# One pool of eight PSUM banks, and fuller rows and columns for small matmuls, in a two-layer decoder

**Profile.** The page is one execution under the profiler, slowest core; times in us unless marked ns, Lnnn a source line. Parts: engine busy times, 40 slices in busy tenths (PEclk is TensorE's granted clock), DMA queues, the critical chain, the costliest instruction groups (busy, mean ns, idle before and its releaser), DMA issues.

```text
span 418.8 us, 13646 instructions; the slowest of 8 cores (405.8 to 418.8 us)
## 1 busy us (share of the span) xinstructions
PE 364.2 (87%) x5346; PEld 288.1 (69%) x5346; DVE 256.7 (61%) x675; ACT 276.2 (66%) x719; POOL 241.2 (58%) x480
## 2 busy tenths in 40 slices
PE   4997998797988997889678988899999899779995
PEld 2866666565777776769567776588666578558874
DVE  1534387865367758663844457566255997898671
ACT  2343528347874767666678798867879985679433
POOL 3760065688679488864888755604022204876875
PEclk9995699989895589756769889659989999779999
DMA  7224001101000030100101000000000000000001
GB/s 170 86 98 161 3 1 40 37 5 37 2 5 2 2 78 3 38 2 3 29 12 39 4 3 2 2 1 2 2 2 0 4 2 3 0 1 2 9 8 38
DMA packets 11095, 9.80 MB, mean 23 GB/s; under 512 B 1145, under 2 KB 10441, under 8 KB 10906
## 3 DMA queue, kind: packets, MB, share of 16 engines
q1 hardware_dynamic: 11034, 8.94, 7.7%
HBM read 5.29 MB, written 0.52 MB: 14 GB/s over the span
## 4 chain that ended last, share of the span: by engine, by line
PE 52%; DVE 20%; ACT 13%; issue 7%; POOL 6%; DMA 1%; POOLq 0%; SPq 0%; ACTq 0%; DVEq 0%
PE psM L955 8%; PE psS L835 4%; PE psM L940 3%; PE psM L997 3%; PE psM L859 3%; PE psM L973 3%; DVE rmax L1389 2%; PE psM L819 2%; PE psM L743 2%; ACT arena L1220 2%; DVE slab L1394 2%; DVE psS L1387 2%; PE psM L988 2%; ACT slab L1129 2%; PE psM L845 2%
## 5 line engine op out<-in xcount | busy, mean ns | idle before, releaser
L1648 POOL TENSOR_SCALAR rstd<-mv 128x1 f32<-128x1 f32 x56 | 12.5, 223 | 72.7 <-DVE mv L1408 69.8
L955 PE MATMUL psM<-arena 128*64 128x64 bf16 x1920 | 46.6, 217 | 8.5 <-issue 2.9
L955 PEld LDWEIGHTS psM<-arena 128*64 128x64 bf16 x1920 | 43.8, 132 | 12.9 <-issue 12.0
L1220 ACT ACTIVATE arena<-psM 128x512 bf16<-128x512 f32 x80 | 44.2, 598 | 9.2 <-PE psM L940 8.7
L835 PE MATMUL psS<-slab 128*64 128x256 f32 x320 | 46.7, 437 | 2.7 <-ACT slab L1141 2.7
L1226 ACT COPY slab<-psM 128x320 f32<-128x320 f32 x64 | 26.6, 435 | 21.9 <-PE psM L955 21.0
L940 PE MATMUL psM<-arena,spread 81*128 81x128 f16 x320 | 30.7, 248 | 6.8 <-ACT arena L1220 2.8
L835 PEld LDWEIGHTS psS<-slab 128*64 128x64 f32 x320 | 24.1, 154 | 16.1 <-issue 8.4
L1172 ACT ACTIVATE x<-hbuf,mv,rstd 128x128 f32<-128x128 f32 x48 | 23.8, 502 | 16.5 <-POOL mv L1653 16.1
L1649 POOL TENSOR_TENSOR rstd<-rstd,mhalf 128x1 f32<-128x1 f32 x56 | 31.8, 567 | 4.7
L1696 POOL TENSOR_TENSOR arena<-slab,hbuf 128x640 f32<-128x640 f32 x16 | 24.3, 1541 | 13.0 <-ACT slab L1226 13.0
(11 more groups left out here) (241 smaller groups left out, 950.8 us busy)
## 6 DMA issues: line engine op xcount, KB each, us to landing
arena<-arena SPq DMA_DIRECT2D x16, 96.0 KB
arena<-arena SPq DMA_DIRECT2D x16, 94.5 KB
pack<-in_pack SPq DMA_DIRECT2D x1, 1378.0 KB, 7.0
pack<-in_pack SPq DMA_DIRECT2D x1, 969.0 KB, 5.1
pack<-in_pack SPq DMA_DIRECT2D x1, 568.5 KB, 4.3
x<-in_x SPq DMA_DIRECT2D x1, 512.0 KB, 4.2
slab<-in_ctx SPq DMA_DIRECT2D x1, 512.0 KB, 6.0
out<-x SPq DMA_DIRECT2D x8, 64.0 KB, 1.5
```

Of the source, the lines that this page charges most:

```text
L955: mm = pe.matmul(ps[b * S:(b + 1) * S, k * 64:(k + 1) * 64], onehot[t][:, n % 4 * NK + k, b * S:(b + 1) * S], rhs, start=(part == 0), stop ...
L1220: act.activation(onehot[t][:, at:at + 4, :].rearrange("p n q -> p (n q)"), ps, ACT.Relu).then_inc(did[f"g0_hot{u}"], 1)
```

**Old kernel.**

- median of 3 runs: 416.88 us
- the profiled execution: 420.57 us, span of its slowest core (core 4) 418.8 us
- spans of the cores in it: 405.8 to 418.8 us
- granted TensorE clock, mean of a core: 0.849 (core 4) to 0.899 (core 3)
- busy on core 4: PE / PEld: 364.2 (87%) / 288.1 us (69%)
- busy on core 4: DVE / ACT / POOL: 256.7 (61%) / 276.2 (66%) / 241.2 us (58%)
- chain that ended last: PE 52%, DVE 20%, ACT 13%, issue 7%, POOL 6%

**Task.**

```python
# 128 sequences of 64 tokens, width 128; cores split the sequences, 16 each = 8 tiles of 128 tokens
# layer 0, self attention (16 heads of 8), with relative terms on queries and keys
scores = einsum('bhqd,bhkd->bhqk', q, k)
pos_emb = dist_emb[pos_l - pos_r + M - 1]
rel_q = einsum('bhld,lrd->bhlr', q, pos_emb)
rel_k = einsum('bhrd,lrd->bhlr', k, pos_emb)
probs = softmax((scores + rel_q + rel_k) / sqrt(D)); ctx = probs @ v
h = ctx @ Wo + bo + hidden_states          # then a layer norm
...
# layer 0, cross attention: 5 sampled positions for each query and head, linear interpolation of K and V
# layer 0, experts: routing over 8 experts by cosine with centroids, top 2, softmax
masked = where(logits >= thresh, logits, -inf); gates = softmax(masked)
# y = sum_e gates[e] * (gelu(x @ w1[e] + b1[e]) @ w2[e] + b2[e])
...
# layer 1, self attention with a latent: kv = x @ Wkv_down.T (64 wide), 8 heads of 32
# layer 1, cross attention: 16 heads of 8, with a mask; layer 1, experts: 8 dense experts, top 2
# each of the six sub-layers is followed by x = layernorm(x + sublayer(x))
```

**Patch.** The two kinds of slots become one pool of eight banks: an M step takes any open bank (one whose neighbour is taken already is preferred), an S step an even bank with the one behind it. All rounds of relative products take four single banks, and the scores of the eight-head attention (`a1_s`) take one bank, not two. The small matmuls change shape: relative products contract 32 rows instead of 16; the two matmuls that read the transposed gates contract 128 rows instead of 8, the rows above 8 being zeros that GpSimd writes (`gates_cols`, a 128x128 memset for each tile in `norm_of_x`); and probabilities times values, in the 16-head attentions, multiply a pair of heads with the values of two pairs (36 columns instead of 18), of which the reader takes the first half. `DEFER`, `LEAD` and `WINDOW` get other values, so the order of steps on each engine is another one throughout.

```diff
@@ -32,7 +32,7 @@
 NEG = -1e9 * float(D8) ** 0.5
 EPS_LN = 1e-5
 UNITS = 512
-M_SLOTS, S_SLOTS = 4, 2
+BANKS = 8
 G_SLOTS = 3
 V_SLOTS = 4
@@ -87,7 +87,7 @@
                   ("a2_qk", PE, ["a2_xTc"], "M a2_qk"), ("a2_kbd", ACTE, ["a2_qk"])]
     v_needs = {"a0": [], "a1": ["a1_latc"], "a2": ["a0_norm", "c_xTc"]}[l]
     steps += [(f"{l}_v", PE, v_needs, f"M {l}_v"), (f"{l}_vc", ACTE if wide else DVE, [f"{l}_v"]),
-              (f"{l}_s", PE, [f"{l}_kbd"] + (["a0_qm"] if l == "a0" else []), *([] if l == "a0" else [f"S {l}_s"])),
+              (f"{l}_s", PE, [f"{l}_kbd"] + (["a0_qm"] if l == "a0" else []), *([] if l == "a0" else ["M a1_s" if wide else "S a2_s"])),
               (f"{l}_shift", DVE, [f"{l}_s"]),
               *([("a0_sub", POOL, ["a0_shift"])] if l == "a0" else []),
               (f"{l}_exp", ACTE, ["a0_sub" if l == "a0" else f"{l}_shift"]),
@@ -153,12 +153,9 @@
 ]
 
 
-def round_slots(n):
-
-    return ("S ra", "S rb") if n % 2 == 0 else ("M r0", "M r1", "M r2", "M r3")
-
-
-SIGNALS = {"r0": 2, "r1": 2, "r2": 2, "r3": 2, "ra": 4, "rb": 4}
+PV_PAIRS = {"a0": 2, "a1": 1, "a2": 2}
+ROUND_BANKS = ("M r0", "M r1", "M r2", "M r3")
+SIGNALS = {"r0": 2, "r1": 2, "r2": 2, "r3": 2}
 OWN_K, OWN_Q = range(0, 2 * HALVES, 2), range(1, 2 * HALVES, 2)
...
@@ -332,7 +330,7 @@
     table = None
     done, missing = {}, {k: len(v[2]) for k, v in steps.items()}
     ready = {k: ARRIVES.get(k[0], 0) for k in steps if not missing[k]}
-    held = {"M": [[] for _ in range(M_SLOTS)], "S": [[] for _ in range(S_SLOTS)]}
+    held = [[] for _ in range(BANKS)]
 
     def freed(uses):
         if not uses:
@@ -342,8 +340,10 @@
 
     while ready:
         best = None
-        open_slots = {kind: sorted((freed(uses), n) for n, uses in enumerate(slots) if freed(uses) is not None)
-                      for kind, slots in held.items()}
+        open_at = {n: freed(uses) for n, uses in enumerate(held) if freed(uses) is not None}
+        open_slots = {"M": sorted((at, n) for n, at in open_at.items()),
+                      "S": sorted((max(open_at[n], open_at[n + 1]), n) for n in range(0, BANKS, 2)
+                                  if n in open_at and n + 1 in open_at)}
         kept_for = {steps[k][3][0][0]: rank[k] for k in ready
                     if k[0] in FIRST and len(open_slots[steps[k][3][0][0]]) < len(steps[k][3])}
         for k, at in ready.items():
@@ -363,9 +363,13 @@
         engine, cost, _, takes = steps[k]
         order[engine].append(k)
         if takes:
-            slots = [n for at, n in open_slots[takes[0][0]] if at <= start][-len(takes):]
-            for (kind, use), n in zip(takes, slots):
-                held[kind][n].append((use, k[1]))
+            slots = [n for at, n in open_slots[takes[0][0]] if at <= start]
+            if takes[0][0] == "M":
+                slots.sort(key=lambda n: n ^ 1 not in open_at)
+            for (kind, use), n in zip(takes, slots[-len(takes):]):
+                held[n].append((use, k[1]))
+                if kind == "S":
+                    held[n + 1].append((use, k[1]))
         if engine == ACTE and k[0] in TABLE_OF and TABLE_OF[k[0]] != table:
             table, cost = TABLE_OF[k[0]], cost + TABLE_LOAD
         end = start + cost
@@ -383,42 +387,42 @@
 
 TABLE_OF = {"f0_gelu": "gelu"} | {f"{l}_exp": "exp" for l in ("a0", "g0", "f0", "a1", "a2", "f1")}
 TABLE_LOAD = 1380
-WINDOW = 126
-LEAD = 1951
+WINDOW = 0
+LEAD = 3234
 FIRST = {"r": 2500}
 DEFER = {
-    "p_xT": -12317, "p_xTc": -163, "p_sq": 5294, "p_sqc": 2366, "p_sk": -1752, "p_skc": 10296, "p_sel": -13303,
...
+    "p_xT": -25, "p_xTc": -24359, "p_sq": -18839, "p_sqc": 8838, "p_sk": -30000, "p_skc": -5841, "p_sel": -625,
...
 }
@@ -440,12 +444,14 @@
             seen[name] = seen.get(name, 0) + 1
     count_at = {k: r + 1 for ranks in rank.values() for k, r in ranks.items()}
     slot_of = {}
-    for kind, slots in held.items():
-        for n, uses in enumerate(slots):
-            signals = 0
-            for before, use in zip([None] + uses, uses):
+    for n, uses in enumerate(held):
+        signals = 0
+        for before, use in zip([None] + uses, uses):
+            if use in slot_of:
+                slot_of[use][2].append(before)
+            else:
                 signals += SIGNALS.get(use[0], 1)
-                slot_of[use] = (kind, n, signals, before)
+                slot_of[use] = (n, signals, [before])
 
     tok = lambda a: a.rearrange("b s d -> (b s) d").rearrange("(t p) d -> t p d", p=P)
     x_t, ctx_t, out_t = tok(A["x"]), tok(A["ctx"]), tok(out)
@@ -457,14 +463,12 @@
         def sem(name):
             return ctx.enter_context(nc.semaphore(name))
 
-        psS = ctx.enter_context(nc.psum_tensor("psS", [P, S_SLOTS, 2 * UNITS], F32))
-        psM = ctx.enter_context(nc.psum_tensor("psM", [P, M_SLOTS, UNITS], F32))
+        banks = ctx.enter_context(nc.psum_tensor("banks", [P, BANKS, UNITS], F32))
 
 
         did = {name: sem(name) for name in dict.fromkeys(n for e in (DVE, ACTE, POOL) for n, _ in order[e])}
         did["rt"] = sem("rt")
-        m_full = [sem(f"m_full{i}") for i in range(M_SLOTS)]
-        s_full = [sem(f"s_full{i}") for i in range(S_SLOTS)]
+        bank_full = [sem(f"bank_full{i}") for i in range(BANKS)]
         dve_step, pool_step = sem("dve_step"), sem("pool_step")
         x_loaded, c_loaded, masks_loaded, spread_loaded = (sem(n) for n in ("x_loaded", "c_loaded", "masks_loaded", "spread_loaded"))
         pack_loaded = [sem(f"pack_loaded{n}") for n in range(len(PACKS))]
@@ -473,7 +477,7 @@
         out_stored = sem("out_stored")
 
 
-        W, packs = {}, []
+        W, whole, packs = {}, {}, []
         for n, pack in enumerate(PACKS):
             tile, at = sb(f"pack{n}", [P, sum(w for name, _, w in pack if name != "emb_rows")]), 0
             packs.append(tile)
@@ -481,6 +485,7 @@
                 if name == "emb_rows":
                     continue
                 W[name] = tile[0:rows, at:at + width]
+                whole[name] = tile[:, at:at + width]
                 at += width
         spread_w = sb("spread", [81, 20 * P], F16)
         mask_bs = sb("mask_bs", [B, S], I32)
@@ -528,6 +533,7 @@
         kbd_wide = [w.rearrange("p (t b h r) -> p t b h r", t=2, b=2, h=4) for w in work]
         probsT = [w.rearrange("p (n q) -> p n q", n=HP) for w in work]
         hT = [w[:, 512:1024] for w in work]
+        gates_cols = [slab[:, t, 2048:2048 + P] for t in range(TILES)]
         gated_in = [w.rearrange("p (e d) -> p e d", e=E) for w in probs]
         gated_T = [w.rearrange("p (e q) -> p e q", e=E) for w in work]
@@ -589,26 +595,23 @@
 
         def filled(name, i):
 
-            kind, s, n, _ = slot_of[(name, i)]
-            return (m_full if kind == "M" else s_full)[s], n
-
-        def emptied(name, i):
-
-            kind, s, _, before = slot_of[(name, i)]
+            bank, n, _ = slot_of[(name, i)]
+            return bank_full[bank], n
+
+        def emptied(name, i, half=0):
+
+            before = slot_of[(name, i)][2][half]
             return done(READ_BY[before[0]], before[1]) if before else (filled(name, i)[0], 0)
 
         def slot(name, i):
-            kind, s, _, _ = slot_of[(name, i)]
-            return psM[:, s, :] if kind == "M" else psS[:, s, :]
-
-        def round_use(n, j):
-            uses = round_slots(n)
-            return uses[j * len(uses) // GROUPS][2:]
+            bank, _, before = slot_of[(name, i)]
+            return banks[:, bank:bank + len(before), :].rearrange("p b n -> p (b n)")
+
+        def round_use(j):
+            return ROUND_BANKS[j][2:]
 
         def round_bank(n, j):
-
-            at = j % (GROUPS // len(round_slots(n)))
-            return slot(round_use(n, j), n)[:, at * UNITS:(at + 1) * UNITS]
+            return slot(round_use(j), n)
 
         def weights(eng, n, seen={}):
@@ -731,25 +734,25 @@
                     pe.wait_ge(*done("p_emb", w))
                     for u in range(GROUPS):
                         pe.wait_ge(*done(("p_sqc", "p_skc")[w], u))
-                    uses = [use[2:] for use in round_slots(n)]
-                    for use in uses:
-                        pe.wait_ge(*emptied(use, n))
+                    for j in range(GROUPS):
+                        pe.wait_ge(*emptied(round_use(j), n))
                     for i in range(CH):
                         for p, r in on_partition_halves():
                             for j in range(GROUPS):
                                 a = CH * g + i
                                 at = SPAN * j + a
-                                rows = slice(32 * j, 32 * j + K16)
+                                rows = slice(32 * j, 32 * j + 32)
                                 mm = pe.matmul(round_bank(n, j)[r, i * P:(i + 1) * P], emb[w][rows, p, S - 1 - at:2 * S - 1 - at],
                                                (queries, keys)[w][rows, a], start=True, stop=True)
                                 if i == CH - 1:
```

(61 more changed lines are left out.)

**After the run.** The kernel now needs 5.4% less time.

The changed kernel takes 395.51 us (median of 4 runs, 393.10 to 396.06) against 418.29 us (415.72 to 420.36) for the kernel before on the same chip: a ratio of 0.9456, 95% interval 0.9361 to 0.9550. That is 5.4% faster; the forecast was 407 us with 393 to 418 as its range, so the way was right and the size was not. Some executions of a program on all eight cores take a little longer, with the cores of one die at a lower clock; the ratios leave these out, the medians do not.

The account below looks back on a forecast made before the run. The prediction took TensorE, not running at full clock, to bound the kernel. From 416.9 us, minus 7 for the clock, plus 2 for wider value products and minus 5 for waits gave 407 us, range 393 to 418 us.

Parts of the forecast that it names:

- What bounds the kernel: TensorE bounds most of the length, matmuls busy for 364.2 of 418.8 us, but its clock is at half in places.
- The clock term: On the slowest core, fuller matmuls and a denser order together raise the clock by 0.02 to 0.03: minus 7 us.
- Its price: Between cores 4 and 6 of the kernel before, 0.01 of clock goes with about 2.8 us.
- the other two terms: Wider value products at plus 2 us, and TensorE's shorter waits at minus 5 us.
- The rows it pointed at: Core 4's clock at half in 30 to 40 us, while the small relative products run, and in 130 to 140 us.
- The wider columns: Value products with 36 moving columns cost some 4 ns more each, over 512 of them: plus 2 us.
- Fewer waits: Pool and new order cut TensorE's idle time, the 3.2 us two-bank wait and other short waits: minus 5 us.

**Why the way was right and the size was wrong.**

**What bounds the kernel: right.** It was argued that TensorE sets the time and loses it to half clock rather than to work. The changed kernel runs the same 5346 matmuls, and the mean of its cores' busy time fell from 355.6 to 326.1 us, while that of VectorE, ScalarE and GpSimd stayed within 4 us on the slowest core. In the changed kernel TensorE holds less of the chain that ended last, 30% and not 52%, so the next gain of clock may be worth less; that was not tried.

**The main cause.** The gain is TensorE's clock. Matmul time spent at 1.2 GHz fell from 93.7 to 31.7 us (mean of the cores), and half of that difference, what it is worth by estimate, is 31.0 us. Work at full speed by the same estimate rose by 1.5 us (308.8 to 310.3) and the time without matmuls by 4.4 us (57.8 to 62.2): -31.0 + 1.5 + 4.4 = -25.1, which is the mean span's way from 413.4 to 388.3 us. The Trainium skill, "TensorE: Matmul & The Clock Gate", Terms, puts the price of throttling at the throttled time times one less the ratio; by that, an estimate, the 103.1 us at half clock before and the 40.3 us after are 31.4 us apart. The trace agrees nearly: the same matmuls were busy for 29.5 us less. It does not agree for every matmul: the relative products lost 9.1 us of half clock and only 0.6 us of busy time, the scores 10.3 and 5.0 us.

**The clock term was mis-sized: this is the step that failed.** The prediction took a rise of 0.02 to 0.03 on the slowest core, worth minus 7 us, without a row behind the size. On the slowest cores of the two profiled executions the clock went from 0.849 to 0.942, a rise of 0.093, and on the mean of the cores from 0.875 to 0.948, a rise of 0.073; half of the matmul time at half clock that went is 31 us. Its price, 2.8 us for 0.01 of clock, read off two cores of the kernel before, was low too: 31.0 us for 0.073 are 4.3. With 2.8 and the mean rise, 20 us, the sum comes to 394 us with the other two terms as forecast, but that would be luck: the clock gave 11 us more than the 20, and the rest of the account, minus 3 us in the forecast, came out at plus 6. It had not asked how much half clock there was to win: 103 us on the mean core.

**Where the clock came from: two sources.** With only the fuller shapes in the kernel before, it took 410.20 us, ratio 0.9760 (0.9684 to 0.9835), at a clock of 0.923. With only the new order and the pool, all three shapes put back, it took 405.77 us, ratio 0.9615 (0.9512 to 0.9718), at 0.911. Each brings busy time at half clock from 93.7 to under 59 us. The shares of the order and of the pool in the second are not told apart. The prediction named both but could not size either.

**The rows it pointed at were the wrong ones.** It showed the relative products at half clock as the first evidence. Putting only those back at 16 rows gave a clock of 0.931 and, within some 3 us, the same time, a ratio of 0.9457 against 0.9456: they start 31 ns apart at the lower level and 30 ns at the upper. The shapes that pay are the other two. On the chip where all three shapes put back gave a ratio of 0.9615 (401.11 to 407.92 us), with the relative products alone put back the kernel took 395.15 to 399.21 us. Singly the two are not clear of the noise: 18 columns for the value products alone gave a ratio of 0.9517, 8 rows for the gates alone 0.9541, against 0.9456.

**The wider columns: too dear, by 2 us.** It forecast plus 2 us for 36 columns instead of 18 in the products of probabilities and values. One of them does last longer, 227 ns instead of 212, but they overlap: as a group they are busy for 21.8 us with 18 and with 36 columns, all else as in the changed kernel.

**Fewer waits: wrong in sign.** It took 5 us off TensorE's idle time for the pool and the new order. The 3.2 us wait for a two-bank slot did go, but the time without matmuls rose by 4.4 us, with a new 6.4 us wait ahead of the transpose of the gates of one tile. A wait of 5.5 to 6.7 us there stands in every kernel with the pool, also with the old ranks, and in none with the old slots. The pool and the ranks only hold the time without matmuls where it was: with the pool and the old ranks it was 83.0 us and the kernel took 422.24 us; with the old slots and the new ranks it was 80.4 us and the kernel took 437.31 us (ratio 1.0425, 1.0307 to 1.0543). As a pair, on top of the new shapes, they are worth 13 to 15 us (410.20 to 395.51 us, ratios 0.9760 to 0.9456).

**What stays open.** Why this order of steps keeps the clock up is not shown. Part of it is thin stretches: in the kernel before, the clock fell 103 times on the 8 cores (the first and last 10 us left out), and in the 5 us ahead of a fall matmuls were busy for 74% of the time, over all time at full clock 86%; in the changed kernel it fell 46 times, at 55% against 86%. But 30 of the 103 falls and 5 of the 46 came with matmuls busy for over 80%. The same page of the Trainium skill (Part 1, "What's actually happening") ties the clock to how busy the array has lately been; the traces bear it out in the mean, and they also show the clock moving with the rows and columns that a matmul fills while the busy share stays about the same: with 16 rows in the relative products it was 0.74 to 0.83 in 20 to 60 us on the eight cores, with 32 rows 0.91 to 0.96, with matmuls busy for 32.5 to 35.6 and 33.6 to 35.4 us of the 40. How far fill and gaps each decide within the new order was not tried.

**What to carry to other kernels.**

Before sizing a change to a TensorE-bound kernel, lay the matmul records over the clock records: half of the busy time at half clock is about the most that a better clock can give, here 47 us, and it is a term of its own. Padding small matmuls to more rows was nearly free here (the relative products were busy for 17.0 us with 16 rows and 16.9 with 32) and lifted the clock, but a higher clock pays only where the matmuls run faster by it, so look at their pace at both levels first. Judge an order of work and the buffers that it runs on as a pair: here, over the two old ones at 410.20 us, the new buffers alone cost some 10 us and the new order alone 27 us.

**What the hardware showed that was not expected.**

- The same matmuls at full-speed equivalent take 306 to 313 us in nine kernels whose busy times run from 326 to 356 us and which have four different orders of work; the granted clock accounts for most of the difference.
- Small matmuls of 16 or 32 rows, 64 weight columns and 128 moving columns in f32 start 31 ns apart on average with the clock at 1.2 GHz and 30 ns at 2.4 GHz, while one of 512 moving columns takes 3.63 / 4 = 0.91 us at the lower level and 1.98 / 4 = 0.50 us at the upper.
- Contracting 32 rows instead of 16 in those matmuls lifted the granted clock of the 40 us that hold them on all eight cores: 0.91 to 0.96 with 32 rows against 0.74 to 0.83 with 16, and against 0.74 to 0.79 in the old order of work; the added rows put nothing into the result.
